# State scan and 8-expert MoE on eight cores: two experts fetched in the head, and the result added into y by DMA instead of gathered at the end

## The chip, the cores and the metric

One Trainium2 chip, all 8 cores, each running the same program on its own 2048 tokens. The metric is device time in microseconds (us) of the slowest core. The profile shows that core, core 7.

## What is computed

The input x is (2, 8192, 1024) in float32. With xn = layernorm(x), the output is

```python
x = x + prb(xn) + moe(xn)

def prb(xn):                       # D_STATE 128
    u, sp = xn @ Wi.T + bi, xn @ Ws.T + bs
    def step(state, inp):
        u_t, sp_t = inp
        state = tanh(state @ A.T + u_t @ B.T) + sp_t
        return state, state @ C.T
    return scan(step, 0, (u, sp)) @ Wo.T + bo

def moe(xn):                       # 8 experts, I = 1024, top 2
    logits = xn @ router_weight
    scores = softmax(top_k(logits, 2))
    # per token and chosen expert:
    gate, up = (xn @ gate_up_proj[e])[..., ::2], [..., 1::2]   # clipped at 7
    return sum_e w_e * ((up + 1) * gate * sigmoid(1.702 * gate)) @ down_proj[e]
```

## The kernel before

Each core has 2048 tokens in 16 tiles of 128 (and one tile of 128 tokens before them, to warm up the state scan). The program has three parts.

**Head.** SyncE (SP) loads 17 tiles of x (`xt`, L341, L343). VectorE (DVE) takes the moments (L642 to L644), ScalarE (ACT) normalises into `xnb`, a ring of four bf16 tiles (L873). SP stores each normalised tile to `xn_rows` in DRAM (L346), and `normalise(tc)` for tc of 5 and more waits until the store of tile tc - 4 has landed (L872). TensorE (PE) transposes a tile (L385), makes the router's logits (L394), and projects four tiles at a time for the state scan (L409, L417, L426). GpSimd (POOL) loads chunks 0 to 3 of expert 0's weights in advance (L274). Weights lie in DRAM in float32 and are cast to bf16 by the DMA. An expert has six chunks: k = 0 to 3 are gate and up of the two column halves (128 x 4608, 1.18 MB as bf16), k = 4 and 5 are the halves of down (128 x 4096). Each chunk has two slots in SBUF, so two experts fit.

Then DVE works out the routing (L677 to L761): the two best experts of each token, each pair's place in a list sorted by expert, and from it the token of each of the 39 x 128 places. The list is cut into 39 blocks of 128 rows; each expert begins a new block. PE sums one-hot matrices for this (L470). DVE then works out for every chunk and step which expert's rows are to be loaded (`ltI`, L774 to L780). POOL gathers a block's rows from `xn_rows` (`gather`, L282), PE transposes them (L482) and DVE copies them to `xT` (L796).

**Main part.** 20 steps j, two blocks each (the last has one). In a step PE does `gate_up(j, h, up)` four times (L547), `down(j - 1, h)` twice (L562), the transposes, and for the first 128 blocks-and-halves one step of the state scan behind each product (L514, with a tanh on ACT, L947). ACT evacuates a down product with the pair's weight into `out` (bf16, L963), and SP stores that block to `pair_rows` in DRAM (L349). POOL issues in each step two indirect loads (one a slot) for each of the six chunks (L277): where the table says that nothing is due, all rows of the DMA are out of bounds and nothing is moved. PE waits in step j until chunk k's loads of all steps up to j have landed (L535, L553). A new expert's chunks 0 to 2 are due in the first step in which a slot is free, and 3 to 5 in the next (L722, L723).

**Tail.** After the last step POOL gathers for each of the 16 tiles the two rows a token has in `pair_rows` (32 gathers, L335), SP loads x again (L355), PE adds the state part (L620, L621) and the two gathered rows (L625, L626) in PSUM, DVE adds x (L852) and SP stores y (L361).

POOL's and SP's instructions run in the order in which they are written, and a wait holds up everything behind it on the same engine. POOL's DMAs share one software queue (q0), SP's another (q1).

Of the kernel before, what the change touches and what calls it, by code (L numbers as in the profile page):

```python
# [6 lines left out]
F32 = mybir.dt.float32  # L7
# [31 lines left out]
NPAIR = 2 * NMC  # L39

# [4 lines left out]
CF_BS, CF_MASK, CF_EPS, CF_P1, CF_PM = 0, 1, 2, 3, 4  # L45
CF_DESC, CF_E1, CF_FIRST, CF_KT, CF_TRI8, CF_I39, CF_N = 8, 16, 24, 32, 168, 232, 272
# [32 lines left out]

def count_read(j, h):  # L80
    return nth(blocks_in(j)[-1], h)


def build_nc():
# [13 lines left out]
    d_rows = nc.dram_tensor("pair_rows", [NB * 128, DM], BF16, kind="Internal").ap()  # L98
    d_y = nc.dram_tensor("y", [NTOK, DM], F32, kind="ExternalOutput").ap()
    x_srcs = [d_xw[0:128, :]] + [d_xm[t * 128:(t + 1) * 128, :] for t in range(NMC)]  # L100

    with ExitStack() as es:
# [23 lines left out]
        o_xT, o_act, o_aT, o_out = take(8192), take(8192), take(4096), take(NOUT * 2048)  # L126
# [9 lines left out]
        def chunk(k, sl):  # L136
            first = (2 * k + sl) * SLOT
            return wall[:, first:first + (SLOT if k < 4 else 4096)]

        x_places = ([o_xa + 4096 * k for k in range(8)]  # L140
                    + [o_w[k] + 2 * SLOT + 4096 * n for k in range(4) for n in range(2)])
        xt = [at("xt%d" % k, [128, DM], F32, x_places[k % 16]) for k in range(NTC)]
        xnT = [at("xnT%d" % k, [128, NDC, 512], BF16, o_w[4 + k] + 2 * SLOT) for k in range(2)]
        xnTw = at("xnTw", [128, NDC, 128], BF16, o_aT)
        BWiT = at("BWiT", [128, NDC, 128], BF16, o_aT + 2048)
        xnb = at("xnb", [128, 4, DM], BF16, o_xg)
# [9 lines left out]
        xa = [o_xa]

        def ra(name, shape, dt):
            n = 1
            for k in shape[1:]:  # L160
                n *= k
            off = xa[0]
            xa[0] += (n * (2 if dt == BF16 else 4) + 31) // 32 * 32
            assert xa[0] <= o_xa + 32768
            return at(name, shape, dt, off)

        oh = ra("oh", [128, NPAIR, 128], BF16)
        sT = at("sT", [128, NTOK], BF16, o_xa)
        wfm = at("wfm", [128, NTOK], BF16, o_xa + 4096)
        lt = at("lt", [128, 2, 2 * NCK * NPS], F32, o_xa)  # L170
        G = at("G", [128, NTOK], BF16, o_xa + 8192)
        rhs = ra("rhs", [128, NPAIR, 3 * NB], BF16)
        ohb = ra("ohb", [128, NPAIR, NB], BF16)
        cmp = ra("cmp", [128, 2 * NCK, NPS, 8], F32)
        L = ra("L", [128, NMC, 8], F32)
        L2 = ra("L2", [128, NMC, 8], F32)
        eqt = ra("eqt", [128, NMC, 8], F32)
        Mf = ra("Mf", [128, 2, NMC, 8], F32)
        posb = ra("posb", [128, NMC, 8], F32)
        pm = ra("pm", [128, 2, NMC, 8], F32)  # L180
        gt = ra("gt", [128, 8, 17], F32)
        s88 = ra("s88", [128, 8, 8], F32)
        w16 = ra("w16", [128, NMC, 16], BF16)

        tmp = sb("tmp", [128, 8, 512], BF16)
# [13 lines left out]
        G6 = sb("G6", [128, NCK, 8], F32)  # L199
        mm2 = sb("mm2", [128, 2, 8], F32)  # L200
# [7 lines left out]
        tk = sb("tk", [128, 3 * NB], F32)  # L208
        tok = sb("tok", [128, NB], F32)
        tokI = sb("tokI", [128, NB], I32)  # L210
        sbf = sb("sbf", [128, NB], F32)
        sbi = sb("sbi", [128, 2, NB], I32)
        tb = sb("tb", [128, NB], I32)
        ltI = sb("ltI", [128, 2 * NCK * NPS], I32)
        lt0 = sb("lt0", [128, 2, 2 * NCK], F32)
        lt0I = sb("lt0I", [128, 2 * NCK], I32)
        e8i = sb("e8i", [128, 4, 8], I32)
        Bbi = sb("Bbi", [128, 1], F32)

        rt = at("rt", [128, 8, 2, DM], BF16, o_w[0])  # L220
        xr = at("xr", [128, 8, DM], F32, o_w[2])
        yo = at("yo", [128, 8, DM], F32, o_w[4])
# [13 lines left out]
        s_xs = [sem("s_xs%d" % k) for k in range(4)]  # L236
        s_xg = [sem("s_xg%d" % k) for k in range(NXG)]
        s_spec = [sem("s_spec%d" % k) for k in range(4)]
# [22 lines left out]
        def _(g):  # L261
# [33 lines left out]
            for k in range(4):  # L295
                g.wait_ge(s_xs[k], 64)
# [794 lines left out]
```

## Time and profile before

| | us |
|---|---|
| median of 3 runs | 793.05 |
| lowest, highest | 789.57, 897.62 |
| the profiled execution | 791.76 |
| its span on core 7, the slowest | 790.1 |

Between the span and the execution's own time lie 1.7 us. In the rows, "L547 PE MATMUL" is the line of the code, the engine and the operation; a bracket at a row's end says how long the engine sat idle before it and what ended that.

### The profile page before, as it was taken

Reading aid. Unit: us, or ns where it says so; the run is one execution under the profiler, and the core shown is the slowest. Engines: PE = TensorE matmul, PEld = TensorE weight load, DVE = VectorE, ACT = ScalarE, POOL = GpSimd, SP = SyncE. Lnnn points to the kernel's source line nnn. Section 1 sums busy time; section 2 is a strip of 40 time slices with the busy share of each in tenths; the row PEclk is TensorE's granted clock in tenths of the full one; section 3 lists DMA queues with packets and bytes.
Section 4 is the critical chain, followed back from the end, with each engine's and each line's share of the span. In section 5 each row is a group of like instructions: output and inputs, shape, how many; then the busy total and the mean of one; then the engine's idle time right before and its main releaser. Section 6 shows DMA issues by size and latency. Waiting matters only on the chain.

```text
span 790.1 us, 12571 instructions; the slowest of 8 cores (757.6 to 790.1 us)
## 1 busy us (share of the span) xinstructions
PE 563.8 (71%) x3192; PEld 277.0 (35%) x3192; DVE 342.7 (43%) x759; ACT 212.9 (27%) x384; POOL 322.9 (41%) x326
## 2 busy tenths in 40 slices
PE   0303570385889679887989989898998899882574
PEld 0301340232434334443444444444444444430121
DVE  2600555844533425542543553555454544520243
ACT  2303572011323323332333432232323223230000
POOL 1000002573446525546445444564555455514550
PEclk9999776597999989998999999999999999986787
DMA  8996110199967998199389727947983611107998
GB/s 204 303 197 169 54 68 1 27 153 183 186 140 122 174 189 161 38 175 182 61 150 182 144 66 137 223 78 131 200 169 47 141 41 29 28 27 220 332 372 365
DMA packets 56718, 115.94 MB, mean 147 GB/s; under 512 B 31888, under 2 KB 32144, under 8 KB 50512
## 3 DMA queue, kind: packets, MB, share of 16 engines
q0 software_dynamic: 41536, 74.88, 51.4%
q1 hardware_dynamic: 14976, 40.11, 14.3%
q8 instruction: 36, 0.59, 0.3%
q14 instruction: 26, 0.21, 0.1%
q10 hardware_dynamic: 144, 0.14, 0.1%
HBM read 594.00 MB, written 22.81 MB: 781 GB/s over the span
## 4 chain that ended last, share of the span: by engine, by line
PE 37%; DMA 21%; issue 13%; DVE 10%; another core or an unknown queue 8%; ACT 4%; SPq 3%; POOL 1%; DVEq 1%; ACTq 0%; POOLq 0%
PE pb L547 16%; DMA wall<-W,ltI 13%; PE pb L562 12%; DMA xn_rows<-xnb 6%; SPq L341 3%; DMA xr<-xm 2%; DVE tmp L801 2%; PE ptr L491 2%; PE ptr L482 1%; PE pb L409 1%; DVE tmp L810 1%; DVE tmp L807 1%; POOL wall L277 1%; PE prec L514 1%
## 5 line engine op out<-in xcount | busy, mean ns | idle before, releaser
L277 POOL DMA_INDIRECT wall<-W,ltI x228 | 229.3, 1006 | 268.3 <-DVE tmp L807 119.7
L547 PE MATMUL pb<-wall,xT 128*128 x1248 | 298.3, 390 | 27.7 <-DMA wall<-W,ltI 24.9
L547 PEld LDWEIGHTS pb<-wall,xT 128*128 128x128 bf16 x1248 | 120.4, 100 | 164.5 <-issue 48.6
L562 PE MATMUL pb<-wall,aT 128*128 x624 | 145.5, 388 | 6.4 <-DMA wall<-W,ltI 4.8
L801 DVE TENSOR_TENSOR tmp<-pb,wall 128x512 bf16<-128x512 f32 x78 | 53.6, 688 | 137.2 <-PE pb L547 122.1
L562 PEld LDWEIGHTS pb<-wall,aT 128*128 128x128 bf16 x624 | 60.8, 100 | 75.9 <-issue 15.0
L947 ACT ACTIVATE gw<-prec 128x64 bf16<-128x64 f32 x96 | 21.5, 224 | 196.1 <-PE prec L514 126.8
L963 ACT ACTIVATE out<-pb,tk 128x512 bf16<-128x512 f32 x78 | 54.2, 695 | 68.2 <-PE pb L562 62.9
L807 DVE TENSOR_TENSOR tmp<-pb,wall 128x512 bf16<-128x512 f32 x78 | 53.5, 685 | 39.4 <-PE pb L547 33.4
L810 DVE TENSOR_TENSOR tmp<-tmp 128x512 bf16<-128x512 bf16 x78 | 32.8, 420 | 78.0 <-ACT tmp L951 74.7
L957 ACT COPY aT<-ptr 128x1024 bf16<-128x1024 bf16 x39 | 39.5, 1012 | 80.9 <-PE ptr L491 50.7
L813 DVE SCALAR_TENSOR_TENSOR act<-tmp 128x512 bf16<-128x512 bf16 x78 | 54.1, 694 | 10.5 <-DVE tmp L810 5.5
L951 ACT ACTIVATE tmp<-tmp 128x512 bf16<-128x512 bf16 x78 | 46.1, 630 | 41.8 <-DVE tmp L802 31.2
L385 PE MATMUL pb<-ca_s,xnb 128*128 128x128 bf16 x136 | 14.4, 270 | 51.8 <-ACT xnb L873 51.8
L482 PE MATMUL ptr<-ca_s,xg 128*128 128x128 bf16 x312 | 25.3, 228 | 32.7 <-DVE xT L796 24.6
L277 POOL DMA_INDIRECT xg<-xn_rows,tokI x39 | 40.0, 1026 | 18.1 <-issue 10.2
L277 POOL DMA_INDIRECT wall<-W,lt0I x12 | 14.7, 1222 | 78.9 <-DVE lt0I L737 76.0
L852 DVE TENSOR_TENSOR yo<-pb,xr 128x512 f32<-128x512 f32 x32 | 20.2, 685 | 60.0 <-issue 31.5
L277 POOL DMA_INDIRECT rt<-pair_rows,posi x32 | 31.9, 997 | 24.4 <-DMA pair_rows<-out 10.2
L482 PEld LDWEIGHTS ptr<-ca_s,xg 128*128 128x128 bf16 x312 | 19.8, 101 | 42.2 <-issue 39.5
L873 ACT ACTIVATE xnb<-xt,stat 128x1024 bf16<-128x1024 f32 x17 | 21.1, 1242 | 40.4 <-DMA xn_rows<-xnb 39.6
L385 PEld LDWEIGHTS pb<-ca_s,xnb 128*128 128x128 bf16 x136 | 11.3, 121 | 54.4 <-issue 53.2
(162 smaller groups left out, 428.5 us busy)
## 6 DMA issues: line engine op xcount, KB each, us to landing
pair_rows<-out SPq DMA_DIRECT2D x39, 256.0 KB
xt<-xm SPq DMA_DIRECT2D x16, 512.0 KB, 24.4
xr<-xm SPq DMA_DIRECT2D x16, 512.0 KB
y<-yo SPq DMA_DIRECT2D x16, 512.0 KB, 12.5
wall<-W POOLq DMA_DIRECT2D x4, 1152.0 KB, 17.0
xn_rows<-xnb SPq DMA_DIRECT2D x16, 256.0 KB, 2.0
wall<-W,ltI POOLq DMA_INDIRECT x228
xg<-xn_rows,tokI POOLq DMA_INDIRECT x39
```

Of the source, the lines that this page charges most:

```text
L277: g.indirect_dma_start(out=dst, out_offset=None, in_=src, in_offset=bass.IndirectOffsetOnAxis(ap=idx, axis=0), bounds_check=top, oob_is_er ...
L385: ins = t.transpose(tA[tc % 2][:, dc * 128:(dc + 1) * 128], xnb[:, tc % 4, dc * 128:(dc + 1) * 128], eye)
L482: ins = t.transpose(t6[:, dc * 128:(dc + 1) * 128], xg[:, b % NXG, dc * 128:(dc + 1) * 128], eye)
L547: ins = t.matmul(bank[:], xT[:, b % 4, dc, :], weights(b, o_w[k], dc), start=(dc == 0), stop=(dc == NDC - 1))
L562: ins = t.matmul(pb[4 + b % 2][:], aT[:, b % 2, fc, :], weights(b, o_w[4 + h], fc), start=(fc == 0), stop=(fc == NDC - 1))
L801: c.after(c.inc(v.tensor_tensor(gg, pb[b % 2][:], bias(b, 2 * h), ALU.add), s_gr))
L807: c.after(c.inc(v.tensor_tensor(uu, pb[2 + b % 2][:], bias(b, 2 * h + 1), ALU.add), s_ur))
L810: then(v.tensor_tensor(tt, gg, sg, ALU.mult))
L813: ins = v.scalar_tensor_tensor(act[:, b % 4, h * 512:(h + 1) * 512], uu, 1.0, tt, ALU.add, ALU.mult)
L951: c.inc(a.activation(tmp[:, 4 * (b % 2) + 2, :], tmp[:, 4 * (b % 2), :], ACT.Sigmoid, scale=ALPHA), s_sg)
L957: c.inc(a.copy(aT[:, b % 2], t6.rearrange("p (a b) -> p a b", a=NDC)), s_aTv)
L963: c.inc(a.activation(out[:, b % NOUT, h * 512:(h + 1) * 512], pb[4 + b % 2][:], ACT.Copy, scale=tk[:, 2 * NB + b:2 * NB + b + 1]), s_o)
```

## The change

1. **Head.** x tiles are normalised in place (`xn[tc]` lies on `xt[tc]`; 14 places, of which the last three tiles reuse three), so no ring and no wait for a store; the transposed tiles have four buffers of their own. POOL loads all six chunks of expert 0 and chunks 0 and 1 of expert 1 in advance, and the other four of the second expert as soon as the routing is known. Two projections are moved behind the logits.
2. **Routing.** What the first gather does not need is put behind it: the load tables, now in six parts inside step 0, and the pair weights with a second one-hot sum (L676).
3. **Load times.** An expert's six chunks are spread over up to three steps instead of two.
4. **Output.** SP copies x to y in DRAM right after the stores of xn (17 DMAs). `out` is float32, and each block's rows are added to y by an indirect accumulating DMA. The state part is made in steps 12 to 19, two tiles a step, copied to SBUF by ACT and added to y by a plain accumulating DMA. An add waits until the one before it has landed: 39 + 16 = 55 in one chain. `pair_rows`, the gathers, the second load of x and the tail's products are gone.

```diff
-            for k in range(4):
-                g.wait_ge(s_x[9 + 2 * k], 16)
+            for k in range(NCK):
+                g.wait_ge(s_x[min(9 + k, NXP - 1)], 16)
                 g.dma_start(chunk(k, 0), d_W[k][0:128, :]).then_inc(s_spec[k], 16)
+            g.wait_ge(s_xTh, 12)
+            g.wait_ge(s_xsB, 64)
+            for k in range(2):
+                g.dma_start(chunk(k, 1), d_W[k][128:256, :]).then_inc(s_spec1[k], 16)
...
+            def first_load(k):
+                g.wait_ge(s_spec[k], 16)
+                if k < 2:
+                    g.wait_ge(s_spec1[k], 16)
+                else:
+                    g.wait_ge(s_md, k)
+                rows_by(chunk(k, 0), d_W[k], lt0I[:, 0:1], s_w[k], top_w)
+                n = 1 if k < 2 else 2
+                rows_by(chunk(k, 1), d_W[k], lt0I[:, n:n + 1], s_w[k], top_w)
...
+            def one_more():
+                if adds[0] == 0:
+                    g.wait_ge(s_yx, 16 * (NMC + 1))
+                else:
+                    g.wait_ge(s_sc, 16 * adds[0])
+                adds[0] += 1
+
+            def add_rows(b):
+                g.wait_ge(s_o, nth(b, 1))
+                one_more()
+                g.indirect_dma_start(out=d_y, in_=out[b % NOUT][:], in_offset=None,
+                                     out_offset=bass.IndirectOffsetOnAxis(ap=toS[:, b:b + 1], axis=0),
+                                     compute_op=ALU.add).then_inc(s_sc, 16)
+
+            def add_state(mc):
+                g.wait_ge(s_ss, 2 * (mc + 1))
+                one_more()
+                g.dma_start(d_y[mc * 128:(mc + 1) * 128, :], ssm[mc % 2][:], accum_op=ALU.add).then_inc(s_sc, 16)
...
+            for mc in range(NMC):
+                s.dma_start(d_y[mc * 128:(mc + 1) * 128, :], d_xm[mc * 128:(mc + 1) * 128, :]).then_inc(s_yx, 16)
+            s.dma_start(d_y[NTOK:NTOK + 128, :], d_xm[0:128, :]).then_inc(s_yx, 16)
...
+            def state_part(mc):
...
+                for h in range(2):
+                    if mc + h > 0:
+                        t.wait_ge(s_ss, 2 * mc + h)
+                    hs = slice(h * 512, (h + 1) * 512)
+                    t.matmul(prec[:], sT[:, ts], WoCT[:, hs], start=True, stop=False, skip_group_check=True)
+                    t.matmul(prec[:], wfm[:, ts], bdo[:, hs], start=False, stop=True,
+                             skip_group_check=True).then_inc(s_mss, 1)
...
-                if tc >= 4:
-                    a.wait_ge(s_xTh, tc - 3)
-                    if tc >= 5:
-                        a.wait_ge(s_xs[tc % 4], 16 * ((tc - 4 + 3) // 4))
-                c.inc(a.activation(xnb[:, tc % 4, :], xt[tc][:], ACT.Identity, bias=st[:, 16:17],
+                c.inc(a.activation(xn[tc][:], xt[tc][:], ACT.Identity, bias=st[:, 16:17],
```

POOL's program from one gather of two blocks to the next, in the kernel before, is this (`wall<-W,ltI` are the weight loads, two to a chunk):

```order
L277 DMA xg<-xn_rows,tokI 128x1024 x2
L277 DMA wall<-W,ltI 128x4608 x6
L277 DMA wall<-W,ltI 128x4096 x4
L277 DMA wall<-W,ltI 128x4608 x2
L277 DMA xg<-xn_rows,tokI 128x1024 x2
```

In the changed kernel the same stretch, in a step from 12 on (`y<-out,toS` adds a block's rows, `y<-ssm` a tile of the state part):

```order
L310 DMA xg<-xn_rows,tokI 128x1024 x2
L310 DMA wall<-W,ltI 128x4608 x2
L352 DMA y<-ssm_93 128x1024
L310 DMA wall<-W,ltI 128x4608 x4
L352 DMA y<-ssm_94 128x1024
L310 DMA wall<-W,ltI 128x4096 x4
L345 DMA y<-out_91,toS 2176x1024
L310 DMA wall<-W,ltI 128x4608 x2
L345 DMA y<-out_92,toS 2176x1024
L310 DMA xg<-xn_rows,tokI 128x1024 x2
```

Four adds now stand among the twelve loads and two gathers; in steps before 12 only the two `y<-out`.

DVE's program ahead of the main part ended before with the token list, the slot table and the load tables (`cmp` of 1920 elements), and then the first blocks' `xT`:

```order
L761 TENSOR_SCALAR tokI<-tok 128x39
L765 TENSOR_TENSOR cmp<-cf_s,e_104 128x312
L766 TENSOR_TENSOR cmp<-cmp,e_104 128x312
L767 TENSOR_REDUCE sbf<-cmp 128x39
...
L774 TENSOR_TENSOR cmp<-key,cf_s 128x1920
L776 TENSOR_TENSOR cmp<-cmp,cf_s 128x1920
L777 TENSOR_REDUCE lt<-cmp 128x240
...
L796 COPY xT<-ptr 128x1024 x2
```

Now a table part of 320 elements stands between one block's gate and the next:

```order
L888 COPY xT<-ptr 128x1024
L914 TENSOR_LOAD tb x2
L881 REGISTER_ALU
L893 TENSOR_TENSOR tmp<-pb,wall 128x512
L894 TENSOR_SCALAR tmp<-tmp 128x512
L860 TENSOR_TENSOR cmp<-key,cf_s 128x320
L862 TENSOR_TENSOR cmp<-cmp,cf_s 128x320
L863 TENSOR_REDUCE lt<-cmp 128x40
L864 TENSOR_SCALAR lt<-lt 128x40
L865 SCALAR_TENSOR_TENSOR lt<-lt 128x40
L866 TENSOR_SCALAR ltI<-lt,cf_s 128x40
```

Six such parts, and the 25 small operations from `nS` to `key`, have moved from before the first `xT` to behind it.

## Rows read from the trace of the kernel before

**Rows 1.** The page's first line.
```profile
span 790.1 us, 12571 instructions; the slowest of 8 cores (757.6 to 790.1 us)
```

**Rows 2.** Spans of the fastest and the slowest core.
```profile
core 1: 757.6 us, clock 0.885
core 7: 790.1 us, clock 0.911
```

**Rows 3.** Busy time of each engine in five stretches of core 7.
```profile
core 7: us, PE busy (x) PEld busy (x) DVE busy (x) ACT busy (x) POOL busy (x), PEclk, DMA share, GB/s
0.00:35.00 35.00, 8.53 (x90) 7.38 (x90) 16.30 (x43) 11.80 (x19) 3.64 (x11) 1.00 0.95 250
35.00:80.00 45.00, 7.59 (x66) 4.50 (x66) 2.57 (x7) 6.61 (x9) 1.58 (x3) 1.00 0.85 189
80.00:158.70 78.70, 33.13 (x275) 19.68 (x272) 50.36 (x165) 28.68 (x31) 14.71 (x12) 0.65 0.12 39
158.70:714.60 555.90, 478.61 (x2639) 231.81 (x2640) 253.19 (x515) 165.12 (x324) 271.05 (x269) 0.96 0.67 126
714.60:790.10 75.50, 35.96 (x129) 13.65 (x127) 20.24 (x32) 0.69 (x1) 31.91 (x32) 0.75 0.95 337
```

**Rows 4.** Timeline of the head: two advance loads, and tile 5's normalisation.
```profile
39.68 0.53 POOL L274 DMA_DIRECT2D wall<-W  x1 [3.75 <-DMA xt<-xm]
56.92 0.53 POOL L274 DMA_DIRECT2D wall<-W  x1 [16.71 <-DMA xt<-xm]
70.92 1.24 ACT L873 ACTIVATE xnb<-xt,stat 128x1024 bf16<-128x1024 f32 x1 [39.59 <-DMA xn_rows<-xnb]
```

**Rows 5.** Timeline of DVE in the routing.
```profile
113.70 0.29 DVE L677 COPY L<-pb 128x128 f32<-128x128 f32 x1 [0.59 <-PE pb L394]
...
123.57 0.17 DVE L691 TENSOR_SCALAR wv<-wv 128x16 f32<-128x16 f32 x1 [4.76 <-ACT wv L934]
...
126.30 0.17 DVE L705 TENSOR_TENSOR e<-e 128x8 f32<-128x8 f32 x1
...
130.95 0.26 DVE L733 SCALAR_TENSOR_TENSOR cmp<-key,cf_s 128x96 f32<-128x96 f32 x1
...
145.71 0.47 DVE L765 TENSOR_TENSOR cmp<-cf_s,e 128x312 f32<-128x312 f32 x1
146.29 0.48 DVE L766 TENSOR_TENSOR cmp<-cmp,e 128x312 f32<-128x312 f32 x1
...
148.42 2.15 DVE L774 TENSOR_TENSOR cmp<-key,cf_s 128x1920 f32<-128x1920 f32 x1
...
156.43 0.69 DVE L796 COPY xT<-ptr 128x1024 bf16<-128x1024 bf16 x1
```

**Rows 6.** Timeline of PE: first transposes of gathered rows, first gate product.
```profile
150.22 1.01 PE L482 MATMUL ptr<-ca_s,xg 128*128 128x128 bf16 x8 [5.40 <-DMA xg<-xn_rows,tokI]
157.26 1.01 PE L482 MATMUL ptr<-ca_s,xg 128*128 128x128 bf16 x8 [6.04 <-DVE xT L796]
158.73 3.24 PE L547 MATMUL pb<-wall,xT 128*128 x8 [0.45 <-issue]
```

**Rows 7.** Who PE waited for, 158 to 705 us: us, times, longest.
```profile
PE pb L547 <- DMA wall<-W,ltI: 24.9, 8, 5.3
```

**Rows 8.** Timeline of PE: the first gate products of two successive steps.
```profile
661.85 3.62 PE L547 MATMUL pb<-wall,xT 128*128 x16
...
684.41 1.89 PE L547 MATMUL pb<-wall,xT 128*128 x8
```

**Rows 9.** Timeline of the main part's end and the tail's start.
```profile
712.88 1.89 PE L562 MATMUL pb<-wall,aT 128*128 x8 [3.37 <-DMA wall<-W,ltI]
...
714.86 0.69 ACT L963 ACTIVATE out<-pb,tk 128x512 bf16<-128x512 f32 x1 [4.51 <-PE pb L562]
...
720.00 1.01 POOL L277 DMA_INDIRECT rt<-pair_rows,posi  x1 [0.27 <-issue]
```

**Rows 10.** DMA issues: KB each, median us from issue to landing.
```profile
y<-yo SPq DMA_DIRECT2D x16, 512.0 KB, 12.5
...
xn_rows<-xnb SPq DMA_DIRECT2D x16, 256.0 KB, 2.0
```

More of the change, by code:

```diff
@@ L77, in nth, with add_order, adds_through, state_adds_through @@
     return 4 * j + h * len(blocks_in(j)) + b % 2 + 1
+def add_order():
+    order = []
+    for j in range(NPS + 1):
+        order += [("rows", b) for b in blocks_in(j - 2)[1:]]
+        if STATE <= j < STATE + 8:
+            order += [("state", 2 * (j - STATE)), ("state", 2 * (j - STATE) + 1)]
+        order += [("rows", b) for b in blocks_in(j - 1)[:1]]
+    return order
+def adds_through(b):
+    return add_order().index(("rows", b)) + 1
+def state_adds_through(mc):
+    return add_order().index(("state", mc)) + 1
 def count_read(j, h):
@@ L152, in build_nc @@
         aT = at("aT", [128, 2, NDC, 128], BF16, o_aT)
-        out = at("out", [128, NOUT, DM], BF16, o_out)
+        out_places = [o_out, o_xa + 24576, o_xa + 28672]
+        out = [at("out%d" % k, [128, DM], F32, out_places[k]) for k in range(NOUT)]
+        ssm = [at("ssm%d" % k, [128, DM], F32, o_xa + 8192 + 4096 * k) for k in range(2)]
         cb = at("cb_s", [128, CB_N], BF16, o_out)
[L156 to L165, printed above, removed]
@@ new lines, in _ @@
+            xn_store(1)
+            xn_store(2)
+            s.wait_ge(s_xTh, 1)
+            x_load(14)
+            xn_store(3)
+            xn_store(4)
+            s.wait_ge(s_xTh, 3)
+            s.wait_ge(s_xs1, 16)
+            x_load(15)
+            s.wait_ge(s_xs2, 16)
+            x_load(16)
+            for tc in range(5, NTC):
+                xn_store(tc)
+            for mc in range(NMC):
+                s.dma_start(d_y[mc * 128:(mc + 1) * 128, :], d_xm[mc * 128:(mc + 1) * 128, :]).then_inc(s_yx, 16)
@@ L689, in _ @@
             c.inc(v.tensor_tensor(dm[:], rm[:, 0, :], rm[:, 2, :], ALU.subtract), s_dm)
-            v.wait_ge(s_wm, 1)
-            then(v.tensor_scalar(wv[:, NMC:NPAIR], wv[:, 0:NMC], -1.0, 1.0, ALU.mult, ALU.add))
-            cE, S, ne, seqE, nS, A1, lo, hi, par, is1, far, far0 = (e8[:, k, :] for k in range(12))
+            cE, S, ne, seqE, nS, A1, lo, hi, n3, far, is0 = (e8[:, k, :] for k in range(11))
             tri8 = cf[:, CF_TRI8:CF_TRI8 + 64].rearrange("p (a b) -> p a b", a=8)
@@ L782, in _, with weight_columns @@
+            def weight_columns():
+                v.wait_ge(s_wm, 1)
+                then(v.tensor_scalar(wv[:, NMC:NPAIR], wv[:, 0:NMC], -1.0, 1.0, ALU.mult, ALU.add))
+                c.inc(v.tensor_tensor(rhw[:], ohb[:], bc3(wv[:], P39, 2), ALU.mult), s_rhw)
             slot_a = v.alloc_register()
@@ L961, in out_evac, with state_out @@
                 if h == 0 and b >= NOUT:
-                    a.wait_ge(s_st[b % NOUT], 16 * (b // NOUT))
-                c.inc(a.activation(out[:, b % NOUT, h * 512:(h + 1) * 512], pb[4 + b % 2][:], ACT.Copy,
-                                   scale=tk[:, 2 * NB + b:2 * NB + b + 1]), s_o)
+                    a.wait_ge(s_sc, 16 * adds_through(b - NOUT))
+                c.inc(a.activation(out[b % NOUT][:, h * 512:(h + 1) * 512], pb[4 + b % 2][:], ACT.Copy,
+                                   scale=tkw[:, b:b + 1]), s_o)
+            def state_out(mc):
+                if mc >= 2:
+                    a.wait_ge(s_sc, 16 * state_adds_through(mc - 2))
+                for h in range(2):
+                    a.wait_ge(s_mss, 2 * mc + h + 1)
+                    c.inc(a.copy(ssm[mc % 2][:, h * 512:(h + 1) * 512], prec[:]), s_ss)
             steps = [0]
@@ L1088 @@
     res = run_bass_kernel_spmd(_cache["nc"], in_maps, core_ids=list(range(8)))
-    y = np.concatenate([np.asarray(res.results[core]["y"]) for core in range(8)], axis=0)
+    y = np.concatenate([np.asarray(res.results[core]["y"])[:NTOK] for core in range(8)], axis=0)
     return y.reshape(2, 8192, DM)
```

455 lines of the change are left out of this document (243 added, 212 removed).

## The prediction

> **What bounds the kernel now.** I read the cores first: the slowest is 32 us behind the fastest [rows 2], so the time is that of core 7, whose page and trace I use. Its span is 790.1 us [rows 1], its execution 791.8; the median of the three runs, 793.05, is 1.3 above that. Next the stages, by cutting the span at PE's first gate product (158.7) and at the end of its last down product (712.88 + 1.89 = 714.8; rows 6, 9 and the table in [rows 3]). The head takes 158.7 us, the main part 556, the tail 75.5. They have different limits. The tail has its DMA engines busy 95% of the time and PE less than half: it is transfers, 337 GB/s of them [rows 3]. The main part has PE busy 86% of the time (478.6 of 555.9) at a granted clock of 0.96: PE is the bound, with transfers at 67%. An undisturbed step late in it takes 684.41 - 661.85 = 22.6 us [rows 8]; 20 of them would be 452, so 104 us are scan steps, waits and lower clock. Only 24.9 us are direct waits of gate products for weights [rows 7]. The head is two things: until 80 us the DMA engines are full (0.95, 0.85) and ACT stands 39.6 us until a store of xn has landed [rows 4]; after 80 they are idle (0.12) and a chain of DVE, PE and ACT work goes on at a PE clock of 0.65 [rows 3].
>
> **The tail: -65 us.** 75.5 us go. What comes instead is the end of the chain of adds: blocks 36, 37 and 38 are added one after the other, the first about when `down(19)` runs. One add of 512 KB costs POOL 1.27 us for the issue (1.00 and 0.27 idle between neighbours, [rows 9]) and its landing. The nearest row for a landing is the store of 256 KB of xn in 2.0 us, the farthest the store of y, 512 KB among many others, in 12.5 us [rows 10]. At 337 GB/s [rows 3] another 256 KB take 0.8, and twice as much if y is also read: so T, from one add to the next, is 4 to 6 us, and I take 5.5, near the lone store; the bounds are 4 and 13.8 (12.5 + 1.3). Two adds behind the last product make 11 us: -75.5 + 11 = -64.6.
>
> **The state part in steps 12 to 19: +34 us.** The 64 products (two by two, 16 tiles) go from a transfer-bound tail onto PE's path: at 3.62 us for 16 [rows 8], 0.22 each, they take 14.1. They have one PSUM bank (`prec`), so the second half of a tile waits for ACT's copy: 0.09 from a product's end to ACT (714.77 to 714.86), 0.69 for a 128x512 copy [rows 9], 0.14 from a copy's end to PE (157.12 to 157.26, [rows 5, 6]), 0.92 in all. Per step that is twice 0.92, and 0.7 more at the odd tile, where an evacuation of `out` stands ahead on ACT: 2.5 a step, 20.3 in eight. Sum 34.4; bounds 25 (copies partly hidden) to 45. A step there is then 22.6 + 4.3 = 27 us long. Writing `out` as float32 I cost at nothing: same elements, same engine.
>
> **Step 0: +10 us.** Each of six table parts is three operations of 320 elements, 0.58 apart (146.29 - 145.71), and three short ones of about 0.29: 2.6 us, together 15.7 [rows 5]. DVE works 253.2 / 20 = 12.7 us in an average step [rows 3], so with these and the 1.5 of the weight columns it has 30 us of work in a step of 22.6: +7. The 25 small operations, which took 4.65 us before (126.30 to 130.95), stand between the first and the second `xT`; PE has one block's product of up to 3.24 us [rows 6] beside them: +3. Bounds 4 and 14.
>
> **The head: -11 us.** Two limits, and the later one counts. The first is work. Without the store wait the tiles follow one another as x arrives. The routing chain from 113.70 to 158.73 is 45 us; it loses the wait of 4.76 for the sigmoid, 4.65 of small operations, and the tables' 8.0 (148.42 to 156.43): 28 remain. If the last x tile is through at 90, the first product could come at 118. The second limit is transfers. In [rows 3] the DMA engines are busy 33 + 38 + 9 = 81 us before 158.7. The change adds, ahead of the first gather: chunks 4 and 5 of expert 0, chunks 0 and 1 of expert 1, and its chunks 2 and 3 after the routing (POOL's order puts them before `gather(0)`). Chunks 0 to 3 are 1.18 MB each; at the 189 GB/s of the stretch with the advance loads that is 6.2 us, 5.5 for 4 and 5: 36 us. So 117 us of transfers, with the engines full from 1 us on: the gathers' rows at 118. And SP now copies 17 tiles of x to y, 8.9 MB, from about 88 on, when its last xn store is issued. At 337 GB/s that is 26 us; if reads and writes share that rate, 53. It is on another queue, so it does not stand before the gathers but takes turns with them. What share it gets decides. [Rows 4] show sharing: tile 13 of x had landed at 39.68 and tile 15 only at 56.92, 1 MB in 17.2 us, while weight chunks were under way: the weights had most of the turns. Between 88 and 118 other transfers have 30 us left; for the copy I take half of the turns, so that its 26 us fit in and the gathers land at 118 + 26 = 144, and 3.5 us later (two transposes, one copy) the first product starts at 147.5: -11.2. Bounds: the copy gets nothing, 121.5 (-37); it takes 53 us and goes first entirely, 118 + 53 + 3.5 (+16).
>
> The Trainium skill (page "DMA: Bandwidth & Descriptors", section "Queues, rings and completion order") says that each DMA engine takes turns between its queues at packet granularity. That rule speaks against this head: the copies share with the weights whatever SP and POOL intend, and [rows 4] agree that two queues delay each other.
>
> **Weights in the main part: -15 us.** One load of seven (the second expert's) leaves the main part, and three chunks at once become two: 19 us of transfers in a step become 12, beside 22.6 of work. Of the 24.9 us of waits [rows 7] I let 15 go. Bounds: -35 (all of them, and the clock that comes back with them) and +45, below. Against it stands that stores of `out` double from 256 to 512 KB and become adds, and that POOL now waits in its order: a `y<-ssm` add waits for PE's state part near the step's end, and chunks 2 and 3 for the next step are queued behind it. They then have some 11 us until PE's half h = 1, where two chunks need 12 and the issue: nearly hidden.
>
> The sum: 791.8 - 64.6 + 34.4 + 10 - 11.2 - 15 = 745.4. I forecast **745 us**.
>
> **Rivals.**
>
> *The head is work-bound* (0.20). The weights keep three quarters of the turns, as against x in [rows 4]: the copy delays them by a third of the 30 us that were left at 88, the gathers land at 128 and the first product starts at 131.5. That is 16 us better: 729. Against it: copies from DRAM to DRAM may have longer packets than loads of x.
>
> *Adds crowd the late steps* (0.17). In steps 12 to 17 a step of 27 us has 14 us of weights on average (6 chunks, 36 us, in 2.5 steps), 1.5 of gathers and four adds of up to 4 us of engine time: 32. With 5 to 9 us more in five such steps: 770 to 790.
>
> *Adds are slow, and the kernel gets slower* (0.10). All adds hang in one chain. In eight steps four must fit in 27 us; beyond T = 6.8 the chain sets the pace, and costs 8 x (4T - 27). At T = 8.2 the gain of 46 is gone, and at the 13.8 of the far row the time is 745 + 226 = 971. It is over 2% slower from 8.7 on. For it: the y stores' 12.5 us, although those waited for others in their own queue [rows 10].
> The Trainium skill ("Collectives: The Full Stack", on reduce-scatter) says that an adding transfer needs two source reads and was measured at half the rate of a copy. By that an add's 512 KB would take 3.1 us of engine time instead of 1.6, which is within the T I take; no row here shows one.
>
> *The main part gives more back* (0.08). The first three steps carry no weights any more and the loads of the rest are hidden: -35 in place of -15, 725.
>
> That the advance loads are of no use because an expert is empty, the trace all but excludes: from 80 to 158.7 the engines are idle at 0.12 [rows 3], though four chunks of another expert would have been fetched there had the first one been empty.
>
> **Chances.** Forecast 0.45, then 0.20, 0.17, 0.10, 0.08. Faster than 777 us (2% below 793, about what a measurement tells from no change) are the forecast, the first and the last rival and a third of the second: 0.78. Within 2%: most of the second, 0.10. Slower, by over 2%: 0.12. The range reaches from 697, where the head is work-bound and the weights' waits are gone, to 790, the upper end of the crowded steps.
>
> **What would show it.** In the new profile: first gate product at 147 (121 to 175), with the first gather's wait ended by DMA and not by DVE; no idle ACT in the head; step 0 near 32 us, DVE without a gap; steps 12 to 19 some 4 us longer than undisturbed ones, the copies of `prec` ending PE's waits; the last add landing 11 us after the last product. The prediction is wrong if the issue-to-issue distance of two adds at the end is over 8 us, if POOL stands long before adds in steps 12 to 19 and PE waits for weight loads that move nothing, or if POOL's first add waits for the copy of x.

## The result: slower, 889.75 us

| | before | changed |
|---|---|---|
| median, us | 796.88 | 889.75 |
| lowest, highest | 789.57, 897.62 | 888.16, 936.08 |
| ratio, 95% interval | | 1.124, 1.117 to 1.131 |

The forecast was 745, the range 697 to 790. In some executions of every kernel the cores of one die run some per cent longer; ratios and their intervals leave such executions out, medians and extremes hold them. The page's first line of the changed kernel, and the cores that are used below:

```profile
span 889.0 us, 12700 instructions; the slowest of 8 cores (853.6 to 889.0 us)
```

```profile
core 3: 889.0 us, clock 0.852
...
core 5: 853.6 us, clock 0.856
...
core 7: 863.4 us, clock 0.857
```

[rows 1 to 9] are core 7's; here are its five stretches after the change, cut at the first gate product and at the last down product as in [rows 3]:

```profile
core 7: us, PE busy (x) PEld busy (x) DVE busy (x) ACT busy (x) POOL busy (x), PEclk, DMA share, GB/s
0.00:35.00 35.00, 9.37 (x102) 8.34 (x103) 15.17 (x39) 13.33 (x20) 4.23 (x12) 1.00 0.95 252
35.00:80.00 45.00, 18.96 (x173) 11.54 (x170) 15.96 (x44) 19.51 (x26) 2.12 (x4) 0.73 1.02 194
80.00:186.00 106.00, 21.49 (x156) 12.70 (x157) 27.43 (x109) 14.86 (x13) 17.04 (x18) 0.56 0.99 181
186.00:841.00 655.00, 511.60 (x2735) 243.09 (x2735) 274.07 (x570) 183.74 (x356) 348.97 (x317) 0.91 0.75 123
841.00:863.40 22.40, 0.00 (x0) 0.00 (x0) 0.00 (x0) 0.69 (x1) 3.11 (x2) 0.58 0.30 47
```

The head is 27 us longer (186.0 against 158.7), and where its DMA engines had stood idle at 0.12 they are full at 0.99. The main part is 99 us longer (655.0 against 555.9). The tail is 53 us shorter (22.4 against 75.5). 27 + 99 - 53 = 73, the difference of core 7's spans; core 3, now the slowest, went from 768.4 to 889.0.

**The head.** The routing was not late. The timeline of core 7, where POOL issues the first gathers (the `xg` rows) and PE waits for them:

```profile
127.76 1.01 POOL L310 DMA_INDIRECT xg<-xn_rows,tokI  x1 [0.27 <-issue]
...
182.34 1.01 PE L554 MATMUL ptr<-ca_s,xg 128*128 128x128 bf16 x8 [60.40 <-DMA xg<-xn_rows,tokI]
...
186.03 3.43 PE L621 MATMUL pb<-wall,xT 128*128 x8 [0.72 <-issue]
```

The gather was issued 31 us ahead of the old first gate product and landed 55 us later. In between SP's 17 copies of x, issued from 97.26 on, were under way. Most of that time looks like this (columns as above):

```profile
115.00:160.00 45.00, 5.21 (x32) 3.32 (x32) 9.76 (x46) 0.69 (x2) 13.91 (x14) 0.50 1.01 172
```

The trace's single packets say what filled the DMA engines in these 45 us: 235 packets of the copy, 32 KB and 3.1 us each, together 45.1 us of all 16 engines. POOL's queue got in 434 packets of 4 bytes, 9 ns each, and two of weights, 0.4 us of engine time. Eight weight loads stand ahead of the first gather in that queue, and only two of them move weights; the others leave packets of 4 bytes only.

**The main part.** The waits of core 7 from 186 to 841 us (us, times, longest):

```profile
POOL y L345 <- DMA y<-out,toS: 141.2, 17, 22.0
PE pb L621 <- DMA wall<-W,ltI: 75.0, 18, 9.9
PE prec L654 <- ACT ssm L1061: 24.8, 16, 5.3
PE pb L639 <- DMA wall<-W,ltI: 21.7, 5, 14.4
```

The first row counts 141 us in which POOL stands until one add has landed and the next may go (rows with `y<-ssm` on either side add 40). PE waits 96.7 us for weights, where [rows 7] had 24.9. In 25.7 us of these not one packet of weights ended in POOL's queue (on core 5 in 35.0 of 83.2): there PE waited for loads that move nothing, which stood in order behind adds. How POOL's waits and PE's hang together is seen in the longest step, which begins at 620.7 and ends at 668.6 (47.9 us against 25.9 for the same step before). Core 7's POOL and PE:

```profile
623.19 0.98 POOL L352 DMA_DIRECT2D y<-ssm  x1 [2.89 <-issue]
...
628.27 0.99 POOL L310 DMA_INDIRECT wall<-W,ltI  x1 [0.27 <-issue]
632.02 5.72 PE L621 MATMUL pb<-wall,xT 128*128 x16 [7.22 <-DMA wall<-W,ltI]
634.80 0.98 POOL L352 DMA_DIRECT2D y<-ssm  x1 [5.54 <-DMA y<-ssm]
...
642.42 5.30 PE L621 MATMUL pb<-wall,xT 128*128 x16 [4.22 <-DMA wall<-W,ltI]
645.53 1.62 POOL L345 DMA_INDIRECT y<-out,toS  x1 [4.65 <-DMA y<-ssm]
...
661.19 0.69 ACT L1053 ACTIVATE out<-pb,tkw 128x512 f32<-128x512 f32 x1 [4.71 <-DMA y<-out,toS]
...
661.90 1.60 POOL L345 DMA_INDIRECT y<-out,toS  x1 [12.19 <-DMA y<-out,toS]
...
669.37 0.99 POOL L352 DMA_DIRECT2D y<-ssm  x1 [0.73 <-DMA y<-out,toS]
```

Five adds stand 11.6, 10.7, 16.4 and 7.5 us apart. Between them POOL can't issue the loads that are written behind a waiting add, so these start late; PE waits 7.2 and 4.2 us for them; and ACT waits for an add before it may overwrite `out` (4.71), with the state part's copy behind it.

At the quiet end nothing else is in the queue, and the distance of two adds can be read by itself. Core 5, the last two adds of rows:

```profile
832.48 1.56 POOL L345 DMA_INDIRECT y<-out,toS  x1 [5.69 <-DMA y<-out,toS]
839.60 1.56 POOL L345 DMA_INDIRECT y<-out,toS  x1 [5.56 <-issue]
```

That is 7.1 us, where I had taken 5.5. An indirect add keeps POOL 1.56 us for the issue, not the 1.00 of a gather [rows 9].

### The profile page after: what moved, and what is told of

The parts are those of the page before. It is cut to its first block, busy times and chain, and to the rows that moved or that the text cites. A ratio compares the mean times of both kernels' runs of the same rounds, so it can differ in the third digit from the quotient of the medians.

```text
span 889.0 us, 12700 instructions; the slowest of 8 cores (853.6 to 889.0 us)
## 1 busy us (share of the span) xinstructions
PE 579.3 (65%) x3160; PEld 277.2 (31%) x3160; DVE 332.5 (37%) x761; ACT 231.1 (26%) x416; POOL 373.0 (42%) x353
## 4 chain that ended last, share of the span: by engine, by line
DMA 27%; PE 25%; another core or an unknown queue 19%; issue 10%; DVE 7%; POOL 4%; ACT 4%; SPq 2%; DVEq 0%; ACTq 0%; POOLq 0%
DMA y<-out,toS 12%; PE pb L621 10%; PE pb L639 9%; DMA y<-ssm 8%; DMA xt<-xm 4%; DMA xn_rows<-xn 4%; POOL wall L310 3%; SPq L404 2%; PE ptr L563 2%; ACT out L1053 1%; DVE tmp L893 1%; PE ptr L554 1%; PE prec L586 1%; ACT tmp L1041 1%
## 5 line engine op out<-in xcount | busy, mean ns | idle before, releaser
L621 PE MATMUL pb<-wall,xT 128*128 x1248 | 310.6, 400 | 48.7 <-DMA wall<-W,ltI 28.1
L639 PE MATMUL pb<-wall,aT 128*128 x624 | 163.3, 419 | 13.5 <-DMA wall<-W,ltI 10.0
L345 POOL DMA_INDIRECT y<-out,toS x39 | 62.7, 1609 | 155.4 <-DMA y<-out,toS 99.5
L639 PEld LDWEIGHTS pb<-wall,aT 128*128 128x128 bf16 x624 | 64.8, 106 | 96.8 <-issue 46.2
L1053 ACT ACTIVATE out<-pb,tkw 128x512 f32<-128x512 f32 x78 | 54.1, 694 | 74.2 <-PE pb L639 58.3
L888 DVE COPY xT<-ptr 128x1024 bf16<-128x1024 bf16 x39 | 26.7, 684 | 62.0 <-PE ptr L554 56.9
L449 PE MATMUL pb<-ca_s,xn 128*128 128x128 bf16 x136 | 15.6, 286 | 38.6 <-ACT xn L961 38.6
L586 PE MATMUL prec<-gw,ca_s 128*128 128x64 bf16 x96 | 18.7, 195 | 29.6 <-ACT gw L1037 29.6
L654 PE MATMUL prec<-WoCT,sT 128*128 128x512 bf16 x32 | 12.9, 404 | 31.3 <-ACT ssm L1061 29.5
L352 POOL DMA_DIRECT2D y<-ssm x16 | 15.7, 979 | 33.9 <-issue 12.2
## 6 DMA issues: line engine op xcount, KB each, us to landing
xn_rows<-xn SPq DMA_DIRECT2D x16, 256.0 KB, 27.2
```

Of the source, the lines that this page charges most:

```text
L345: g.indirect_dma_start(out=d_y, in_=out[b % NOUT][:], in_offset=None, out_offset=bass.IndirectOffsetOnAxis(ap=toS[:, b:b + 1], axis=0), co ...
L621: ins = t.matmul(bank[:], xT[:, b % 4, dc, :], weights(b, o_w[k], dc), start=(dc == 0), stop=(dc == NDC - 1))
L639: ins = t.matmul(pb[4 + b % 2][:], aT[:, b % 2, fc, :], weights(b, o_w[4 + h], fc), start=(fc == 0), stop=(fc == NDC - 1))
L1053: c.inc(a.activation(out[b % NOUT][:, h * 512:(h + 1) * 512], pb[4 + b % 2][:], ACT.Copy, scale=tkw[:, b:b + 1]), s_o)
```

## The experiments

"The mix" below is the kernel of e4, the new head with the old output path. Cores 0 to 3 and cores 4 to 7 differ in several of these runs by more than the edits do (last section). So the runs are compared on core 5, which in none of the profiled executions of the experiments shows it. Each line is cut at the first gate product, the starts of steps 2, 12 and 19, and the last down product (us; from the timelines):

| core 5 | head | steps 0, 1 | 2 to 11 | 12 to 18 | 19, last down | tail | span |
|---|---|---|---|---|---|---|---|
| before | 156.3 | 58.0 | 282.6 | 177.2 | 30.6 | 77.9 | 782.6 |
| changed | 185.4 | 60.3 | 299.4 | 239.9 | 48.3 | 20.3 | 853.6 |
| e1 no copy | 141.5 | 59.6 | 300.9 | 234.7 | 47.3 | 20.9 | 804.9 |
| e5 late copy | 145.2 | 92.6 | 296.9 | 243.5 | 48.5 | 20.7 | 847.4 |
| e6 no add | 190.6 | 60.9 | 242.4 | 191.8 | 27.2 | 1.1 | 714.0 |
| e7 no state add | 191.4 | 61.3 | 295.5 | 214.0 | 27.0 | 23.0 | 812.2 |
| e2 plain writes | 186.8 | 61.2 | 272.4 | 206.9 | 29.2 | 15.4 | 771.9 |
| e3 unchained | 186.1 | 59.9 | 263.4 | 202.5 | 28.2 | 13.8 | 753.9 |
| e4 mix | 143.8 | 60.6 | 248.1 | 175.7 | 21.8 | 77.3 | 727.3 |

The profiled execution of before has such a difference on cores 4 to 7 itself; its core 1, free of it, has 154.6, 57.9, 263.8, 176.8, 24.1 and 80.4, together 757.6. Cores differ in their tokens too, so what one core says is set beside others where it matters.

### The head: the copy of x to y

**e1_nocopy**

```diff
-            for mc in range(NMC):
-                s.dma_start(d_y[mc * 128:(mc + 1) * 128, :], d_xm[mc * 128:(mc + 1) * 128, :]).then_inc(s_yx, 16)
```

> The 16 copies of x into y are left out (y lacks x); all else as in the changed kernel. Theory A (the copy, on SP's queue, delays the first gathers): the first gate product comes at 125 to 130 us instead of 186, and the time falls by 45 to 60 us, to 830 to 845. Rival (the weights fetched in advance fill the head by themselves): first product at 155 or later, time above 860.

Measured: 848.25 us (844.25 to 896.09). The kind is theory A's, the sizes are smaller: the first product comes at 141.5, not at 125 to 130, and the time lies just above its range. Core 5 without the copy: SP's queue (packets, MB, share of 16 engines over the span), and PE's first transposes.

```profile
q1 hardware_dynamic: 4784, 13.63, 5.2%
```

```profile
137.78 1.01 PE L552 MATMUL ptr<-ca_s,xg 128*128 128x128 bf16 x8 [17.27 <-DMA xg<-xn_rows,tokI]
```

The head shrinks by 43.9 us, and nothing else by more than 5.2. SP's queue is busy 5.2% of 804.9 = 41.9 us instead of 91.3, which is 10.7% of 853.6 by this row of the changed kernel:

```profile
q1 hardware_dynamic: 5296, 22.02, 10.7%
```

So 8.39 MB of copy take 49.5 us of all 16 engines, 170 GB/s. It took nearly the whole of them before the gathers got theirs. The packets above fit this: queues that take turns by packets share the time as 3.1 us to 9 ns. That the 4-byte packets are what held the gathers back was not tried by itself.

**e5_latecopy**

```diff
+            s.wait_ge(s_xTp, 2)
             for mc in range(NMC):
                 s.dma_start(d_y[mc * 128:(mc + 1) * 128, :], d_xm[mc * 128:(mc + 1) * 128, :]).then_inc(s_yx, 16)
```

> The copy of x to y starts after the transposes of the first two gathered blocks instead of right behind the stores of xn; all else is as in the changed kernel. Theory A (the copy took the DMA engines from the first gathers, 43 us of head; in the first steps, where the engines are idle about half the time, its 50 us of engine time find room): first gate product at 141 to 146 instead of 185 to 188, steps 0 to 3 at most 10 us longer, 889.75 becomes 845 to 860, close to the 848 of the run without the copy. Rival 1 (the copy only moves: it delays the first step's loads and gathers as much as it delayed the head): steps 0 to 3 together 30 to 45 us longer, 875 to 890. Rival 2 (the first add waits for the copy and POOL's queue stands behind it): as rival 1, but with one wait of POOL of over 15 us for the copy in step 2.

Measured: 896.53 us (879.55 to 925.33). My theory fell, rival 1 stands. The head is 40 us shorter and steps 0 and 1 are 32 longer. Core 5 in one stretch of them, and the wait in PE's timeline:

```profile
185.00:205.00 20.00, 0.61 (x8) 0.46 (x8) 7.18 (x19) 0.00 (x0) 1.97 (x2) 0.59 0.98 162
```

```profile
211.62 3.57 PE L622 MATMUL pb<-wall,xT 128*128 x8 [22.99 <-DMA wall<-W,ltI]
```

The engines stay full until 205 and PE waits 23 us for a load of step 1 instead of 60 for the gathers. It is a load that moves nothing: in these 23 us POOL's queue got through 127 packets of gathered rows and 992 of 4 bytes, 2.0 us of engine time, and no weights, while the copy had 18.5. This fits the turns of unlike packets again. Rival 2 is out: POOL never waited for the copy.

**e8_gfirst**, on the mix of e4 below:

```diff
             g.wait_ge(s_lt0, 1)
-            for k in range(NCK - 2):
-                first_load(k)
+            first_load(0)
+            first_load(1)
...
             gather(0)
             gather(1)
+            first_load(2)
+            first_load(3)
             first_load(4)
```

> The mix of the changed head and the output path of before, with one change: the gathers of the first two blocks are issued ahead of chunks 2 and 3 of the second expert, not behind them. The output is complete. Theory A (DMAs of POOL's queue are served in the order of issue: in the mix the first gather, issued at 124.3, lands at 140.2 only behind 2.4 MB of weights): first gate product at 128 to 133 instead of 140 to 144, the rest as before, 760 becomes 746 to 752. Rival 1 (the gathers wait for what is left of the stores of xn and the advance loads, not for those two chunks): first product stays at 138 or later, 755 to 762. Rival 2 (the second expert's chunks are late in its first step): head 12 us shorter, but a wait of PE for weights of 10 us in step 2 or 3, 756 to 762.

Measured: ratio to before 0.961 (0.951 to 0.971), lowest 761.11, above theory A's range. The mix had lowest 759.05 in its first run and 772.84, ratio 0.973 (0.966 to 0.981), in its second: the times don't tell the two apart. Core 5 of the mix, then of this kernel, where PE gets the first gathered rows:

```profile
140.16 1.01 PE L553 MATMUL ptr<-ca_s,xg 128*128 128x128 bf16 x8 [17.55 <-DMA xg<-xn_rows,tokI]
```

```profile
130.65 1.01 PE L555 MATMUL ptr<-ca_s,xg 128*128 128x128 bf16 x8 [5.58 <-DMA xg<-xn_rows,tokI]
```

So the queue is served in order, and the two chunks did stand before the gather. But steps 0 and 1 then took 71.8 us instead of 60.6: step 2 began at 206.1 here and at 204.4 in the mix. This is the kind of rival 2, only that PE waited for the next step's gathers (10.41 us at 164.58) and not for weights. What counts is when all that the first two steps need has landed, not when the first product runs.

### The main part: what the adds cost

**e6_noadd**: `add_rows` and `add_state` are called nowhere, and ACT's waits for them go.

> Leaves out all 55 adds to y (39 of rows, 16 of the state part), so y keeps x; the state part is still computed and copied to SBUF, the copy of x and the head are unchanged. Theory A (the adds are what lengthens the main part; the state part costs about the 34 us I gave it): main part of the undisturbed core 5 from first gate product to last down product 648 becomes 530 to 550, that core's span 853.6 becomes 725 to 745, the slowest core 750 to 770, the tail under 5 us. Rival (weight loads are late for another reason, the spread over three steps or their own volume): core 5's main part stays above 580 and PE's waits for weights above 50 us.

Measured: 750.53 us, ratio 0.940 (0.926 to 0.954). Core 5's main part is 522.3 us (712.9 - 190.6) instead of 647.9, and its span 714.0: more came back than theory A had (530 to 550, 725 to 745), and the rival is out. PE's waits for weights there:

```profile
PE pb L628 <- DMA wall<-W,ltI: 2.0, 1, 2.0
PE pb L610 <- DMA wall<-W,ltI: 2.0, 2, 1.6
```

The loads, their spread and their volume are hidden. The whole span loses 139.6 us on core 5, and as much on the slowest cores (core 1: 888.5 to 748.9, also 139.6; core 3: 144.2), although PE waited there for weights less than before the change (core 3: 38 us against 56). On core 5 the adds cost 126 us of the main part, 57 of them in steps 2 to 11, where there are only two in a step. The slowest core's mean clock is 0.902 instead of 0.852.

**e2_plain**: the same 55 transfers in the same chain, written instead of added.

```diff
-                                     compute_op=ALU.add).then_inc(s_sc, 16)
+                                     ).then_inc(s_sc, 16)
...
-                g.dma_start(d_y[mc * 128:(mc + 1) * 128, :], ssm[mc % 2][:], accum_op=ALU.add).then_inc(s_sc, 16)
+                g.dma_start(d_y[mc * 128:(mc + 1) * 128, :], ssm[mc % 2][:]).then_inc(s_sc, 16)
```

> The 55 adds become plain writes of the same rows, in the same chain and the same queue (y holds the last writer's rows, not the sum). Theory A (what costs is the chain of waits in POOL's order behind weight loads): the time stays within 15 us of 890. Rival B (the adding itself, with its second read, is the price): two adds at the quiet end stand 5 us apart or less instead of 7.1, and the time falls by 50 us or more, below 840.

Measured: 867.31 us (863.53 to 938.02), in the range of neither theory; of B's two signs only the distance of the adds came. The slowest core holds a disturbance of its own (last section) and gains 27 us (cores 1 and 3). On core 5, at 771.9, the adding itself is worth 854 - 772 = 82 us, the largest single part, and on cores 4, 6 and 7 80, 78 and 75. For cores 0 to 3 the size of this part is not shown. POOL's last two writes on core 5:

```profile
754.86 0.98 POOL L345 DMA_INDIRECT y<-out,toS  x1 [3.20 <-DMA y<-out,toS]
759.06 0.95 POOL L345 DMA_INDIRECT y<-out,toS  x1 [3.22 <-DMA y<-out,toS]
```

4.2 us apart, where the adds are 7.1. And POOL's queue on core 5, changed kernel, e2 and e6 in this order:

```profile
q0 software_dynamic: 47472, 95.33, 68.2%
```

```profile
q0 software_dynamic: 47472, 95.33, 58.7%
```

```profile
q0 software_dynamic: 39552, 66.50, 52.6%
```

By the spans, that is 582, 453 and 376 us of all engines. 55 adds take 206.6, 3.76 each; 55 writes of the same 512 KB take 77.5, 1.41 each. An add costs 2.7 writes. (By the packets of 4096 bytes alone, which leaves out what the adds do to other packets, it is 3.61 and 1.42.)

**e3_unchained**: the rows' 39 transfers become stores to a DRAM array of their own and the state part's 16 plain writes to y, both from POOL's queue, each waiting only for its buffer.

```diff
-                one_more()
-                g.indirect_dma_start(out=d_y, in_=out[b % NOUT][:], in_offset=None,
...
+                g.dma_start(d_rows[b * 128:(b + 1) * 128, :], out[b % NOUT][:]).then_inc(s_st[b % NOUT], 16)
```

> The 55 adds become plain float32 stores from POOL, the blocks' to a buffer of their own, which wait only for their data and not for the store before (y lacks the experts' rows, and its tiles are overwritten by the state part). Theory A: POOL stands before no store, steps 2 to 11 come back from 30 us to about 26, and the time falls by 50 to 80 us against 890, to 810 to 840; the head stays at 186. Rival B (bytes in the queue): above 865.

Measured: 827.58 us (780.97 to 841.42), core 5 753.9; in all but the fastest of the four, two cores of one die stood out. So the chain is worth 18 us more once the adding is gone, and the bytes and issues of unchained writes the last 40 (754 to 714). The edit also makes the rows' transfers direct ones to an array of their own, so the 18 hold that too. On core 5 the 140 us of all adds are 82 for adding, 18 for the chain and 40 for float32 output on POOL's queue; taken out in another order the parts could come out otherwise. On cores 4, 6 and 7 the last two are 18 to 47 and 33 to 38.

**e7_nostateadd**: the state part is computed and copied, not added.

> Leaves out the 16 adds of the state part to y; it is still computed and copied to SBUF, and the 39 adds of rows stay in their chain. Theory A (all adds stand in one chain, four a step from step 12 on, and beyond two a step they set the pace): the last eight steps lose most of what they gave away, 889.75 becomes 830 to 850, steps 12 to 18 of core 5 240 becomes 195 to 210, steps before 12 unchanged within 5 us. Rival 1 (every add costs the same wherever it stands, about 100 us / 55 = 1.9 us): 16 x 1.9 = 30, 855 to 865. Rival 2 (the late steps are long because of the state part's products and their waits for ACT, not its adds): under 15 us, 875 or more.

Measured: 862.74 us (ratio 1.081, 1.069 to 1.093), rival 1's range. Core 5 loses 41.4 us, 2.6 for each of the 16 adds; all 55 cost 139.6, 2.5 each. Steps 12 to 18 shrink from 239.9 to 214.0 and steps 19 on from 48.3 to 27.0, but in steps 2 to 11, with 20 adds, 295.5 remain, against 242.4 without any. Theory A put the damage into the crowded steps alone; two adds a step already cost 5 us there.

**e11_halfstate**: is it bytes or rows?

```diff
-                g.dma_start(d_y[mc * 128:(mc + 1) * 128, :], ssm[mc % 2][:], accum_op=ALU.add).then_inc(s_sc, 16)
+                g.dma_start(d_y[mc * 128:(mc + 1) * 128, 0:512], ssm[mc % 2][:, 0:512], accum_op=ALU.add).then_inc(s_sc, 16)
```

> The changed kernel with the 16 adds of the state part cut to 512 of 1024 columns (256 KB each, as many rows and packets); the other half of the state part is left out of y. Theory A (an add's price goes by its bytes): the 16 adds now take 3.70 us of all 16 DMA engines each (core 5: queue q0 is busy 582 us with them and 523 without), halved they take 1.9 each, so q0's time on core 5 is 550 to 557. Rival (an add's price goes by its rows, each of which is read, added and written back in one go): the 16 take nearly as long as whole ones, q0 572 to 582.

Measured on core 5 (span 844.3; the same queue without these 16 adds, in e7, 64.4% of 812.2):

```profile
q0 software_dynamic: 47472, 91.14, 65.8%
```

As many packets, 4.2 MB less, and 555.5 us: 26.7 less than 582.2, where theory A had 550 to 557. With whole adds the 16 take 3.70 us each over e7's 523.1, with half the bytes 2.0: an add's price goes mainly by its bytes. The time, 881.93 and 917.46, tells little from two runs.

### What is left of the change

**e4_mix** has the head, routing and load times of the changed kernel (without the copy of x), and the output path of before: bf16 `pair_rows` stored by SP, and the tail with its gathers.

```diff
-            for mc in range(NMC):
-                s.dma_start(d_y[mc * 128:(mc + 1) * 128, :], d_xm[mc * 128:(mc + 1) * 128, :]).then_inc(s_yx, 16)
...
+            for b in range(NB):
+                s.wait_ge(s_o, nth(b, 1))
...
-            def state_part(mc):
```

> Head, routing and load times of the changed kernel, output path of the kernel before (bf16 rows to pair_rows, gathers and second load of x at the end). Complete. Theory A: first gate product at 125 to 130 us (before: 155 to 159), main part as before or up to 20 us shorter, tail 76 to 80: 735 to 765 in all. Rival (the extra weights hold up the head): first product at 150 or later, 780 or more.

Measured: 777.59 us (759.05 to 813.92), before on the same chip 789.36 (781.76 to 797.16). The first product at 143.8 lies between the two theories' heads: the extra weights do hold it up, by less than the rival had. It was repeated beside e9:

> The same mix as in the fourth run (changed head, routing and load times, output path of before), beside the run with the spread over two steps. All theories: 755 to 765 in undisturbed runs, 3 to 5% under the kernel before on the same chip.

Ratio 0.973 (0.966 to 0.981), lowest 772.84 with before at 791.93; that is less than the forecast 755 to 765. Its median is 798.2, before's 796.65; six of its eight executions are left out of the ratio. By the ratio this version is about 3% below before. The gain is in the head, 12.5 us on core 5 and 14.4 on core 1, and in the waits for weights: on core 1 they were 45.5 us before and are 4.7 here (13.0 in the repetition).

**e9_two**, on the mix:

```diff
-                then(v.tensor_scalar(n3, n3, 1.0, 3.0, ALU.add, ALU.min))
+                then(v.tensor_scalar(n3, n3, 1.0, 2.0, ALU.add, ALU.min))
```

> The mix of the changed head and the output path of before, with an expert's six chunks spread over at most two steps again instead of three (all other load times and the output are the same). Theory A (the spread is worth about the 15 us I gave it: PE's waits for weights were 45.5 us on core 1 before and are 17.7 on core 5 of the mix): PE's waits for weights rise by 10 to 20 us, and the time by as much over the mix that runs beside it. Rival 1 (the waits went away because an expert less is loaded in the main part; the spread does nothing): within 4 us of the mix. Rival 2 (earlier is better, two steps' loads land sooner): 3 to 10 us faster than the mix.

Ratio 0.978 (0.973 to 0.984), which overlaps the mix's, so the time does not tell them apart, where theory A had 10 to 20 us. The waits lean to theory A: PE's waits for weights on core 7, with two steps and then with three:

```profile
PE pb L620 <- DMA wall<-W,ltI: 36.9, 11, 7.7
PE pb L638 <- DMA wall<-W,ltI: 0.3, 1, 0.3
```

```profile
PE pb L620 <- DMA wall<-W,ltI: 14.5, 7, 4.8
PE pb L638 <- DMA wall<-W,ltI: 4.1, 3, 1.9
```

With three steps, 18.6 us of waits less on core 7, 6.2 on core 5 and 10.6 on core 3.

## Why the prediction was wrong

- **The adds in the main part: the step that failed.** The sum had no term for them. I had the chain, the order in POOL's queue ("chunks 2 and 3 for the next step are queued behind it") and its point of decision (T = 6.8), and put them at nothing in the forecast and at a chance of 0.10 as a rival. They cost 126 us of core 5's main part. Two sizes were off. T is 7.1 in quiet, not 5.5, and 7.5 to 16.4 in a loaded step, since an add stands in POOL's queue behind up to four weight loads and has to wait for these as well: my bound of 13.8 from the y stores [rows 10], put aside because those "waited for others in their own queue", was the fitting row, as the adds do the same. And engine time: 55 adds at 3.76 us are 207 us, where the bytes at the tail's rate, 1.6 each, made 86.
- **The rival for this case was too narrow.** It charged only the steps from 12 on, 8 x (4T - 27), which is 11 us at T = 7.1. Of the 126 us, 57 fell in steps 2 to 11.
- **The signs of being wrong.** One came: POOL stands long before adds, and PE waits for loads that move nothing (25.7 us on core 7). Two did not: the last adds are 7.1 apart and not over 8, and POOL's first add did not wait for the copy. The distance at the quiet end was no test of the distance in a loaded step.
- **An add's engine time.** The Trainium skill ("Collectives: The Full Stack", section "The bandwidth ceiling: the fold count and why AG ≠ RS ≠ AR") has an adding transfer at two source reads and half the rate of a copy. That pointed the right way: by it I estimated 3.1 us, the runs show 3.76, 2.7 times a write. I had called 3.1 "within the T I take", but counted it as landing time only, not as load on a part that was busy 0.67 [rows 3].
- **Head, -11.2: +27.3 on core 7, +29.1 on core 5.** The copy's price of 26 us was mis-sized (49.5; my other end was 53), and its share of the turns too: it went ahead of the gathers almost entirely, a case that I had as the bound (+16). The rest of the miss is the base: without the copy the first product comes at 141.5, not at 121.5. I had both limits, work and transfers, end at 118 side by side; but the token list is ready only at 123.4 on core 5 of the mix, and the gathers of 124.3 then stand behind 2.4 MB of weights until 140.
- **The copy's share of the turns.** I took half. The trace has 45.1 of 45 us for the copy: its packets took 3.1 us, and of those that POOL's queue had to get through first, most held 4 bytes. I had named longer packets of a DRAM-to-DRAM copy as a doubt about the rival, and did not put them into the sum. The Trainium skill ("DMA: Bandwidth & Descriptors", section "Queues, rings and completion order") says that a DMA engine takes turns between its queues at packet granularity. The trace agrees, and shows that turns of unlike packets are no equal shares.
- **Tail, -65: -52.9 on core 7, -57.6 on core 5.** Right in kind. 22.4 us come instead of 11: 1.4 until the first of the last two adds, 7.1 to the second, and 13.9 until the end of the span.
- **State part, +34: about 22.** e6 against the mix, steps 12 to the last down product: 219.0 against 197.5, 21.5 us. In undisturbed steps (15 to 18) it is about 4 a step, near the 4.3 I gave; in steps 12 to 14 it took the place of other waits.
- **Step 0, +10: +3.7 on core 7** for steps 0 and 1 together. Before, PE had waited 8.9 us for weights there (3.85, 2.07 and 2.98); these waits went. So DVE's new work there cost about 12.6, within my bounds of 4 to 14; the +10 was right in kind, and what hid most of it was a term of the weights. Each table part was 2.6 us, as forecast.
- **Weights, -15: right only once the adds are gone.** PE's waits for them on core 7 were 26.3 us before and are 8.4 in e6 and 18.6 in the repeated mix; on core 1, 45.5 before, 4.5 and 13.0. In the changed kernel they are 83.2 and 96.7 on cores 5 and 7.
- **The range.** Its lower end does not follow from its reason: a work-bound head (-16) and weights at -35 make 709, and with the head at its bound of 121.5 it is 699, not 697.

That e6 ran in 750.5, near my 745, is chance: its head is 43 us longer than I forecast, its tail 10 shorter, and it has no adds.

## What to carry to other kernels

An add by DMA is not a store: price it with a multiple of the write's engine time (2.7 here) and, if adds are chained in a queue that also carries loads, with the landing behind everything that stands in the queue; then ask what is written behind the waiting add. Where a stage is bound by transfers, moving one of them (e5, e8) moves the wait; only bytes that go, or that land in engine time which stays idle, shorten it. Idle engine time alone is not enough either: a copy in long packets beside a queue of very short ones takes nearly all of the time (e5), and loads that move nothing still have to get through. Before a transfer-bound tail is traded for traffic in the main part, add up engine time: 75 us of tail were given for 207 us of adds and 50 of copy.

## What the runs showed of the hardware

- An accumulating DMA of 512 KB from SBUF to DRAM took 3.76 us of all 16 engines, a write 1.41; half the bytes with as many packets took 2.0 instead of 3.70. Two chained adds were 7.1 us apart, two chained writes 4.2.
- A copy from DRAM to DRAM ran at 170 GB/s, against 372 GB/s for the writes (512 KB in 1.41 us). Its packets were 32 KB, 3.1 us each in the head of core 7, and for each of them the other queue got in about two of 4 bytes.
- POOL's issue of an indirect add took 1.56 us, of an indirect write 0.98.
- One die can be much slower at almost the same clock. In e2 it was so in every run; the profiled one:

```profile
core 1: 861.7 us, clock 0.858
core 2: 834.5 us, clock 0.867
...
core 5: 771.9 us, clock 0.876
```

In it, ACT of core 1 idles with its input ready. The transposes end at 713.8, and the copy of them starts here, while the DMA engines are busy 0.3:

```profile
713.17 0.61 PE L563 MATMUL ptr<-ca_s,act 128*128 128x128 bf16 x8
...
726.73 1.01 ACT L1047 COPY aT<-ptr 128x1024 bf16<-128x1024 bf16 x1 [16.07 <-issue]
```

No semaphore and no transfer of the kernel in the profile ends this wait. What does was not tried and stays open. Cores 1 and 3 of e2 are 90 us above core 5. In the changed kernel the slowest core is 35 us above core 5; how much of that is the same thing, and how much the cores' different tokens, is not shown.
